# Reordering the last two blocks of a gated recurrence with feed-forward: products, norms and moments in another order

### What is the reference?

```python
u = x @ W_in + b_in
g = sigmoid(x @ W_gate + b_gate)
def step(h_prev, u_t, g_t, x_t):
    h_t = tanh(h_prev @ A + u_t @ Bm)
    y_t = h_t @ C.T + u_t @ D.T
    return h_t, g_t * y_t + (1 - g_t) * x_t
ys = scan(step)                            # over the 4096 positions
x1 = layernorm(x + (ys @ W_out + b_out + x))
h  = gelu(x1 @ binarize(w1).T + b1)        # binarize: row mean of |w| times sign(w)
out = layernorm(x1 + (h @ binarize(w2).T + b2))
```

### What does the change do?

On TensorE, `ffn_out(14, 5)` and `ffn_out(14, 6)` each go one `hidden` sooner (NB is 16). On VectorE, the scale and the sum of block 14 are interleaved pair by pair with `hidden_lo(15, 1)`, and the moments of the last pair go ahead of the wait for the first pair's root and its shift. On ScalarE, three `second_norm` of block 12 move: two to between GELU and copy of slices 0 and 1, the third to behind `hidden_hi(15, 3)`, which now stands ahead of `hidden_gelu(15, 4)`.

```diff
@@ ScalarE
-            for c in range(2):
-                hidden_gelu(NB - 1, c)
-                hidden_hi(NB - 1, c)
+            hidden_gelu(NB - 1, 0)
+            second_norm(NB - 4, 1)
+            hidden_hi(NB - 1, 0)
+            hidden_gelu(NB - 1, 1)
+            second_norm(NB - 4, 2)
+            hidden_hi(NB - 1, 1)
             hidden_gelu(NB - 1, 2)
-            second_norm(NB - 4, 1)
             hidden_hi(NB - 1, 2)
             hidden_gelu(NB - 1, 3)
-            second_norm(NB - 4, 2)
-            hidden_gelu(NB - 1, 4)
+            hidden_hi(NB - 1, 3)
             second_norm(NB - 4, 3)
-            for c in range(3, 5):
-                hidden_hi(NB - 1, c)
-            for c in range(5, HC):
+            for c in range(4, HC):
                 hidden_gelu(NB - 1, c)
                 hidden_hi(NB - 1, c)
@@ TensorE
+            ffn_out(NB - 2, 5)
             hidden(NB - 1, 0)
-            ffn_out(NB - 2, 5)
+            ffn_out(NB - 2, 6)
             hidden(NB - 1, 1)
-            ffn_out(NB - 2, 6)
             ffn_out(NB - 2, 7)
             hidden(NB - 1, 2)
@@ VectorE
             hidden_lo(NB - 1, 0)
+            ffn_scale(NB - 2, 0)
             hidden_lo(NB - 1, 1)
-            for pair in range(2):
-                ffn_scale(NB - 2, pair)
-            for pair in range(2):
-                second_sum(NB - 2, pair)
+            second_sum(NB - 2, 0)
+            ffn_scale(NB - 2, 1)
+            second_sum(NB - 2, 1)
             hidden_lo(NB - 1, 2)
@@ VectorE, the end
             done.then_inc(s_sp2, 1)
+            last_moments(1)
             dve.wait_ge(s_last_root, 1)
             nc.vector.scalar_tensor_tensor(out=shift2[:, NB - 1, 0:2], ...).then_inc(s_last_shift, 1)
-            last_moments(1)
             dve.wait_ge(s_last_root, 2)
```

### Where does the old version spend its time?

One profiled execution on the slowest core, in us unless ns is written; L12 is line 12 of the kernel. 1 busy time (PEld: TensorE's weight loads), 2 busy tenths in 40 slices (PEclk: granted clock), 3 DMA queues, 4 the chain that ended last, 5 costly groups with the idle time before them and its releaser, 6 DMA issues.

```text
span 436.9 us, 8056 instructions
## 1 busy us (share of the span) xinstructions
PE 422.2 (97%) x2691; PEld 305.2 (70%) x2691; DVE 361.3 (83%) x788; ACT 309.8 (71%) x570; POOL 305.9 (70%) x304
## 2 busy tenths in 40 slices
PE   7999999999999999999999999999999999999982
PEld 4787887777756777676776867768677676766651
DVE  2666777766466899999999999999999999998574
ACT  1222224655547878889898898988989889797781
POOL 5199722255479977797977979779797797673523
PEclk9999999999999999999999999999999999999997
DMA  7954460000110113435153451434514245151422
GB/s 226 360 151 133 141 144 2 2 0 2 48 51 0 50 48 50 78 69 98 48 98 115 71 108 48 98 104 56 132 48 98 96 54 143 48 98 49 50 98 96
DMA packets 43895, 37.17 MB, mean 85 GB/s; under 512 B 35505, under 2 KB 37297, under 8 KB 43857
## 3 DMA queue, kind: packets, MB, share of 16 engines
q1 hardware_dynamic: 42528, 35.66, 33.6%
q0 software_dynamic: 272, 0.66, 0.6%
q10 hardware_dynamic: 1056, 0.36, 0.3%
HBM read 19.90 MB, written 8.39 MB: 65 GB/s over the span
## 4 chain that ended last, share of the span: by engine, by line
PE 72%; DVE 16%; ACT 4%; issue 4%; DMA 1%; SPq 0%; POOL 0%; POOLq 0%; DVEq 0%; ACTq 0%
PE bank L1049 17%; PE bank L1037 14%; PE bank L925 10%; PE bank L881 8%; PE bank L793 7%; DVE hid L1393 7%; PE bank L786 6%; PE bank L896 3%; PE bank L867 3%; ACT hid L644 3%; PE bank L778 3%; DVE gT L1406 3%; DVE bank L1376 3%; DVE bank L1399 2%; DVE gT L1388 2%
## 5 line engine op out<-in xcount | busy, mean ns | idle before, releaser
L1037 PE MATMUL bank<-xT,w1s 128*128 128x512 f16 x512 | 126.9, 380 | 2.4 <-DVE hid L1393 1.7
L1049 PE MATMUL bank<-w2s,hid 128*128 128x256 f16 x1024 | 125.3, 273 | 0.9 <-DVE gT L1406 0.8
L1049 PEld LDWEIGHTS bank<-w2s,hid 128*128 128x128 f16 x1024 | 98.6, 98 | 31.4 <-issue 5.6
L636 ACT ACTIVATE bank<-bank,b_col,alpha 128x512 f32<-128x512 f32 x128 | 96.8, 756 | 15.3 <-PE bank L1037 14.9
L1393 DVE SCALAR_TENSOR_TENSOR hid<-bank,small,hid 128x512 f16<-128x512 f32 x128 | 94.6, 740 | 14.9 <-ACT hid L644 14.9
L644 ACT ACTIVATE hid<-bank,small 128x512 f16<-128x512 f32 x128 | 86.6, 692 | 19.0 <-PE bank L1049 17.8
L1037 PEld LDWEIGHTS bank<-xT,w1s 128*128 128x128 f16 x512 | 46.0, 98 | 48.0 <-DVE hid L1393 7.1
L410 POOL TENSOR_TENSOR ys_lo<-gT,ys_hi 128x512 fp32r<-128x512 f32 x30 | 38.3, 1278 | 24.8 <-ACT ys_hi L609 24.8
L793 PE MATMUL bank<-hu,w_rec 128*128 128x128 f32 x208 | 45.5, 300 | 1.1 <-DVE hu L1156 0.9
L405 POOL TENSOR_TENSOR gT<-gT,xT 128x512 f32<-128x512 f32 x30 | 38.3, 1276 | 11.2 <-DVE gT L1279 11.0
L426 POOL TENSOR_TENSOR gT<-x_rows,b_row 128x1024 f32<-128x1024 f32 x16 | 38.0, 2378 | 9.6 <-DMA xT<-gT 9.6
(11 more groups left out here) (145 smaller groups left out, 807.7 us busy)
## 6 DMA issues: line engine op xcount, KB each, us to landing
x_load<-in_L_attn_x SPq DMA_DIRECT2D x16, 512.0 KB, 3.6
gT<-in_L_attn_x SPq DMA_DIRECT2D x15, 512.0 KB, 3.8
out_rows<-gT SPq DMA_DIRECT2D x15, 512.0 KB, 3.4
gT<-in_L_ffn_w SPq DMA_DIRECT2D x2, 1024.0 KB, 11.4
gT<-in_L_attn_x SPq DMA_DIRECT2D x4, 128.0 KB, 2.8
out_rows<-gT SPq DMA_DIRECT2D x2, 256.0 KB, 2.1
xT<-gT SPq DMA_TRANSPOSE x28, 4.1
w_gate<-in_L_attn_W_gate ACTq DMA_DIRECT2D x1, 256.0 KB, 7.6
```

Source lines behind the costliest of these rows:

```text
L636: nc.scalar.activation(bank[which][:, :], bank[which][:, :], ACT.Gelu, bias=b1_col[:, c:c + 1], scale=alpha1[:, c:c + 1]).then_inc(s_gelu, 1)
L1037: done = nc.tensor.matmul(bank[which][:, :], w1s[:, c, k, :], x1T[:, n, :, part, :, k, :], start=(k == 0 and part == 0), stop=(k == KD - 1 ...
L1049: done = nc.tensor.matmul(bank[tile // 2][:, tile % 2 * DM:(tile % 2 + 1) * DM], hid[:, c % 3, part, tile * P:(tile + 1) * P], w2s[:, :, c ...
```

### How long did it take before?

| | |
|---|---|
| median of 3 runs | 439.53 us (438.86 to 439.70) |
| profiled execution, its own time | 438.74 us |
| its span in the profile | 436.9 us |
| TensorE matmul busy | 422.2 us (97%) |
| VectorE busy | 361.3 us (83%) |
| ScalarE busy | 309.8 us (71%) |
| GpSimd busy | 305.9 us (70%) |
| mean granted TensorE clock | 0.994 of full speed |

### What did the forecast say?

TensorE's order was taken to set the end, though it waits where the change acts. From 439.53 us, about 1.5 us of waits and 0.4 us at the very end were subtracted: 437.6 us, range 436.9 to 438.9.

### Faster or slower?

Change in run time: -0.44%.

The changed kernel takes 437.12 us (median of 8 runs, 436.87 to 439.40) against 439.32 us before (median of 8 runs, 438.45 to 441.21). The ratio is 0.9956, with a 95% interval of 0.9936 to 0.9975: faster by 1.1 to 2.8 us.

What follows compares the result with a forecast made beforehand.

Steps and rivals of the forecast that it cites:

- The W2 products of slice 5 of block 14 fill TensorE's wait of 0.89 us: TensorE before hidden(15, 0): eight products needing slice 5 only, about 0.9 to 1.0 us, fill the 0.89 us wait.
- The remainders of slices 0 and 1 come about 1 us sooner: Block 15: remainders of slices 0 and 1, and with them hidden(15, 3) and (15, 4), come about 1 us sooner.
- The wait of 0.84 us for the first residual sum of block 14 goes: TensorE before block 15's first W2 products: 0.84 us wait goes, 0.25 us new wait for second sum; about 1.5 us altogether.
- The W2 products of slice 6 of block 14 end about 0.9 us sooner: ScalarE's 1.92 us wait before copying slice 0 ends about 0.9 us sooner; a block 12 norm goes into this idle time.
- The last pair's moments ahead of the shift bring 0.4 us at the end: Kernel's end: moments follow statistics ending at 431.73 instead of starting at 432.28; second root and last normalisation gain about 0.4 us.
- The way to slower: ScalarE, hidden_hi(15, 3) ahead of GELU 4: becomes chain for slices 4 to 7; 440.5 us if so; slower 0.06.

### Why was the prediction right, and where its steps were not?

The forecast was 437.6 us (436.9 to 438.9), faster by 1.9 us; the kernel took 437.12 us, and the ratio of 0.9956 is 1.9 us (1.1 to 2.8). The main cause is TensorE's new order: alone it shortened the closing by 1.37 us (437.88 us, ratio 0.9975 to the kernel before), and with it put back the rest of the change made no difference (ratio 1.0014, interval 0.9987 to 1.0041). Some of the steps behind the sum were off. That their errors nearly cancelled (1.9 us in the sum, 1.73 us in the closing by the traces) is luck.

Times in the closing are counted here from an anchor, the start of the W2 products of slice 4 of block 14; "the first part" goes from there to the scaling that follows the last products of the first pair (19.91 us before, 18.37 us after).

- *The W2 products of slice 5 of block 14 fill TensorE's wait of 0.89 us ahead of the first-layer products of block 15.* Right. They run on from those of slice 4 without a gap, and the first-layer products of block 15 start where they did, 1.92 us behind the anchor.
- *The remainders of slices 0 and 1 come about 1 us sooner.* Right in kind, more in size: from the anchor, their starts moved from 6.39 to 4.86 us and from 7.75 to 6.60 us, by 1.53 and 1.15 us.
- *The wait of 0.84 us for the first residual sum goes, and 0.25 us of new wait for the second sum stays: 0.89 + 0.84 - 0.25 = about 1.5 us.* The sum was right, two terms were not. The new wait was 0.53 us, twice as long: behind the first sum VectorE does the second pair's scale before the second sum, so that sum starts 419.19 - 417.80 = 1.39 us after the first. And a third wait, 0.33 us for the remainder of slice 1 ahead of first-layer slice 4, was not in the sum; the greater part of it went too, as slice 4 starts 2.01 us behind slice 2 instead of 2.28, and 1.79 us behind it with TensorE's order alone. The first part is 1.54 us shorter. The interleaving of scales and sums is worth only 0.39 us (first part 18.76 us with it put back), not the 0.84 us of the wait that it takes away.
- *The W2 products of slice 6 of block 14 end about 0.9 us sooner, and a norm of block 12 goes into the rest of the 1.92 us that ScalarE idled for them ahead of its copy of slice 0.* This step failed. The products were moved ahead of the first-layer products of slice 1 as well as brought forward by the filled wait, so with TensorE's order alone the copy could start 1.75 us sooner, 3.91 instead of 5.66 us behind the anchor. That leaves 0.18 us of idle time, not the 1.0 us into which the norm (0.59 us) would have fitted. With the norm in between, the copy starts 1.17 us behind the GELU's start instead of 0.93, and the part of the third wait that stayed is the result. With ScalarE's old order put back the first part is 18.15 us instead of 18.37, so this part of the change costs 0.22 us by the trace (436.70 us against 437.12, from different series of runs, too close to count). The Trainium skill (Perfetto Trace Analysis, Tensor Engine Instruction (MATMUL, LD_WEIGHTS)) says that ScalarE's execution queue is strictly first in, first out; the order in the trace agrees, as ScalarE idled 1.54 us ahead of the copy of slice 3 while a norm of block 12, whose inputs were ready, stood behind it.
- *The last pair's moments ahead of the shift bring 0.4 us at the end.* The mechanism was right and the issue of the last store came 0.47 us sooner, but the end came only 0.19 us sooner. The sum stopped at the normalisation and took the store behind it as unchanged. It follows the first pair's store by 0.39 us instead of 0.85, and from its issue to the end of the span it is 2.77 instead of 2.49 us; with the first pair's store left out it was 2.46 us.
- *The way to slower: the copy of slice 3 ahead of GELU 4 makes ScalarE the chain for slices 4 to 7.* It did not happen. ScalarE did wait there, 1.54 us for TensorE, but caught up: the copy of the last slice waited 0.18 us for TensorE, as before the change, so the wait cost nothing at the end.

By parts, from the anchor to the end of the span, each on top of those before it: TensorE's order 1.37 us, scales and sums 0.39, norms -0.22, moments 0.19; together 1.73 us, which is what the traces differ by. The order matters: without TensorE's new order the scales, sums and norms together gain 0.02 us in the first part. The median moved by 2.20 us; the 0.5 us more are within the spread of the runs, as the kernel before had a median of 439.32 us in 8 runs and of 438.88 us in 31 others.

### What carries over to other kernels?

A wait on the bounding engine is filled best with work whose inputs are already there and whose result the other engines wait for: that gains the wait and moves the whole chain behind it. When work moves ahead of a wait and of other work too, it gains both, here 1.75 us and not 0.9. Idle time that a second edit is to fill is read from the timeline as the first edit leaves it. Follow the last gain through to the last byte: a store that is issued sooner may only queue behind its neighbour.

### What did the runs show that was not expected?

Two stores of 256 KB on one queue share the engines' bandwidth: issued 0.85 us apart they left a dip to 98 GB/s, issued 0.39 us apart they made one burst of about 344 to 426 GB/s. From the issue of the second store to the end of the span it was then 2.77 us, against 2.49 us before and 2.46 us without the first store; the 0.28 us more came off the gain of 0.47 us. The Trainium skill (DMA: Bandwidth & Descriptors, Issuing engines are not separate DMA queues) says that all transfers end up on the same 16 engines; the single burst agrees for two transfers of one issuer, and no run here tried two issuers.

The anchored traces repeat closely: of seven kernels, the stretches that their edits leave alone agreed to 0.02 us (from the first scaling after the last products to the issue of the last store 6.28 and 6.30 us with the late moments of the last pair, 5.83 and 5.84 us with the early ones), while the whole times of a kernel spread over about 1.5 us and more. A part of 0.2 us is shown by such a stretch, not by the time.
